# Scores ahead of the head transposes in TensorE's step of a two-layer attention kernel

### What does this kernel compute?

```python
q  = ln(fp8_linear(ln_out, wq))      # 16 heads of 128, in 8 groups of 2
k  = ln(fp8_linear(ln_out, wk));  v  = fp8_linear(ln_out, wv)     # 8 heads
qx = ln(fp8_linear(ln_out, wqx))
kx = ln(cond @ w_kv_x[:half].T);  vx = cond @ w_kv_x[half:].T
core = softmax(q @ k.T * scale) @ v
xout = softmax(qx @ kx.T * scale) @ vx
out  = fp8(concat(core, xout)) @ wproj.T
```

### What was edited?

In each step TensorE issues `scores` for unit n-3 before `transpose_heads` for unit n-2. Both helpers, their waits and their signals are as they were, and so are the other engines.

```diff
@@ -1326,12 +1326,12 @@
                 u = live(0)
                 if u is not None:
                     project(u, u % G, u // G)
+                u = live(LAG_S)
+                if u is not None:
+                    scores(u, u % G)
                 u = live(LAG_T)
                 if u is not None:
                     transpose_heads(u, u % G, prep_at(n, "T"))
-                u = live(LAG_S)
-                if u is not None:
-                    scores(u, u % G)
 
                 if n == TOKENS_AT + 2:
                     pe.wait_ge(evP_done, UNITS)
```

### What did one profiled run look like?

How to read it: one execution, slowest core, us unless ns; L and a number is a source line. 1 busy time by engine, 2 the same in 40 slices (tenths; PEclk the granted TensorE clock), 3 DMA queues, 4 the chain that set the end, 5 groups by cost and what they waited for, 6 DMA issues and landing times.

```text
span 684.1 us, 13415 instructions
## 1 busy us (share of the span) xinstructions
PE 603.5 (88%) x4105; PEld 538.8 (79%) x4105; DVE 500.7 (73%) x1506; ACT 467.2 (68%) x1450; POOL 365.6 (53%) x726
## 2 busy tenths in 40 slices
PE   1779999999999999999999875899999885199995
PEld 1568988988988898889999765677878675199995
DVE  6899999999999999999999976754454676200111
ACT  5789999999999999999999963522232462122221
POOL 1588786787877877877777616800000134712222
PEclk9999999999999999999999996999999998589998
DMA  8852000000000000000004306550000571481000
GB/s 307 313 91 34 1 2 1 2 1 2 1 2 1 2 1 3 1 1 2 2 1 170 103 1 234 187 181 1 0 1 1 202 319 35 125 226 65 16 18 16
DMA packets 17478, 45.73 MB, mean 67 GB/s; under 512 B 2518, under 2 KB 11298, under 8 KB 14976
## 3 DMA queue, kind: packets, MB, share of 16 engines
q1 hardware_dynamic: 15296, 39.63, 16.4%
q0 software_dynamic: 2112, 5.25, 3.3%
HBM read 40.13 MB, written 7.10 MB: 69 GB/s over the span
## 4 chain that ended last, share of the span: by engine, by line
PE 66%; DVE 19%; POOL 5%; ACT 4%; issue 4%; DMA 1%; POOLq 0%; SPq 0%; DVEq 0%; ACTq 0%
PE PS L1239 10%; PE PS L1366 8%; PE PS L1266 6%; PE PS L1242 6%; PE PS L1516 6%; PE PS L1384 5%; PE PS L1527 5%; PE PS L1280 5%; PE PS L1258 4%; PE PS L1289 4%; PE PS L1273 3%; DVE heads L849 2%; DVE st L842 2%; PE PS L1375 1%; DVE nmax L836 1%
## 5 line engine op out<-in xcount | busy, mean ns | idle before, releaser
L434 POOL TENSOR_TENSOR sm<-sm,consts 128x6 f32<-128x6 f32 (+3 forms) x76 | 127.4, 1676 | 6.0
L422 POOL TENSOR_TENSOR sm<-st 128x6 f32<-128x6 f32 (+3 forms) x76 | 18.2, 240 | 197.9 <-DVE st L1076 92.4
L1239 PE MATMUL PS<-WL,XQ 128*128 128x256 f32 x384 | 100.7, 298 | 10.1 <-DVE WL L827 7.9
L545 ACT ACTIVATE prob<-PS,nmax 128x128 f32<-128x128 f32 x256 | 93.9, 424 | 7.5 <-DVE nmax L836 7.4
L1239 PE MATMUL PS<-WH,XQ 128*128 128x256 f32 x384 | 95.4, 284 | 0.0
L849 DVE TENSOR_SCALAR heads<-heads,sm 128x128 f32<-128x128 f32 x320 | 87.6, 340 | 0.3 <-POOL sm L434 0.2
L1239 PEld LDWEIGHTS PS<-WL,XQ 128*128 128x128 f32 x384 | 73.8, 192 | 12.1 <-issue 8.2
L842 DVE BATCH_NORM_STATS2 st<-heads 128x6 f32<-128x128 f32 x384 | 80.0, 276 | 3.5 <-ACT heads L533 2.8
L579 ACT ACTIVATE CAT<-PS,rsm 128x128 bf16<-128x128 f32 x256 | 77.8, 454 | 5.1 <-PE PS L1280 4.7
L1239 PEld LDWEIGHTS PS<-WH,XQ 128*128 128x128 f32 x384 | 74.1, 193 | 0.0
L1266 PE MATMUL PS<-KT,QT 128*128 128x128 f32 x512 | 69.7, 280 | 4.0 <-ACT prob L545 4.0
(11 more groups left out here) (195 smaller groups left out, 1508.3 us busy)
## 6 DMA issues: line engine op xcount, KB each, us to landing
WI<-wiwo SPq DMA_DIRECT2D x8, 1024.0 KB, 8.6
WO<-wiwo SPq DMA_DIRECT2D x8, 1024.0 KB, 11.0
wraw<-wqkv SPq DMA_DIRECT2D x7, 768.0 KB, 9.6
W<-w SPq DMA_DIRECT2D x3, 1408.0 KB, 7.6
WX<-wkvx SPq DMA_DIRECT2D x8, 256.0 KB, 10.3
WP<-wproj POOLq DMA_DIRECT2D x4, 512.0 KB, 5.2
ein<-zeros SPq DMA_DIRECT2D x16, 80.6 KB, 1.9
eres<-zeros SPq DMA_DIRECT2D x16, 80.0 KB, 1.9
```

The costliest lines, as they stand in the source:

```text
L434: tt(rows(8, 1), rows(9, 1), const(0, 1), ALU.pow).then_inc(hrstd, 1)
L545: last = nc.scalar.activation(prob[:, g % 2, j], pS[:, j], ACT.Exp, bias=nmax[:, g % 2, j:j + 1], accum_out=psum_[:, g % 2, j:j + 1])
L1239: mm(pP[:, at // 512, at % 512:at % 512 + 256], XQ[:, b % 2, t, k], W[:, g, k, at:at + 256], start=(k == 0 and W is WL), stop=(k == KD - 1 ...
```

### What were the times without the change?

| what | value |
|---|---|
| median of 3 runs | 684.32 us |
| profiled execution | 685.9 us, span in the trace 684.1 us |
| mean granted TensorE clock | 0.961 |
| busy, share of the span | PE 88%, PEld 79%, DVE 73%, ACT 68%, POOL 53% |
| chain that ended last | PE 66%, DVE 19%, POOL 5%, ACT 4%, issue 4% |

### What was expected?

It took attention as bound by TensorE, VectorE and ScalarE, all some 97% busy, with a loop closing each step; 0.3 to 0.45 us over some 55 steps, taken as 20 us, gave 704 us, between 693 and 714 in 8 of 10 cases.

### Did it help?

New time over old: 1.0507, so slower.

The kernel with the new order takes 719.7 us (median of 5 runs, 716.27 to 719.77) against 683.35 us (5 runs), a ratio of 1.0507 with a 95% interval of 1.048 to 1.0535: 36 us slower. The profiled execution took 716.27 us, with a span of 714.5 us in the trace and a mean granted TensorE clock of 0.967.

What follows compares the result with a forecast made beforehand.

Steps and rivals of the forecast that it cites:

- ScalarE will wait for the queries, 0.58 us later than now and handovers on top: Attention step: queries can't start before 207.58 us, after exponentials, scores (0.89) and transposes (0.82); engine handovers come on top.
- The loop closes once per step and nothing absorbs the delay: Attention: later queries move keys, output scaling and next exponentials, which release the next scores, so the delay isn't absorbed.
- A step becomes 0.3 to 0.45 us longer, near 6.17 us: Attention: claimed growth of each step from later queries, less existing waits that vanish.
- the 0.11 us of waits that vanish: ScalarE in attention: its existing waits, 0.11 us per step on average, were to disappear.
- Over some 55 steps: Attention stage, taken as some 320 us: the step growth counted over some 55 steps gives 16 to 25 us, 20 taken.
- The earlier scores bring nothing: Attention: VectorE reads the scores only two microseconds later, behind its statistics, so earlier scores gain nothing.
- The way to the other side: Attention: ScalarE's operations shorten or hidden slack absorbs the stall, VectorE limits at 5.8 us, scores cover TensorE's waits; 682 us.

### Why the prediction had the right mechanism and too small a size

The main cause of the slowdown from 683.35 to 719.7 us: with the scores ahead, ScalarE gets the transposed queries only after the exponentials have ended and scores and transposes have both run. This closes a loop from the exponentials through scores, head transposes, copies of queries and keys, and output scaling to the next exponentials. It takes 6.17 us, and 7.08 in every eighth step, where a step took 5.80 on average. From 60 to 330 us ScalarE waits 0.63 us per step for the transposes; before it waited for none there. That the loop and not TensorE's rate sets the step is shown by four runs. With 0.7 us of TensorE's work per step left out of the new kernel the time stayed at 720.3 us. With two of the four score products moved behind the transposes, at equal work, it fell to 698.8 us. With both edits it fell to 691.9 us, and seven of eight steps took 5.72 us, the loop less the 0.45 us of two products. With the old order and the wait for the exponentials ahead of the transposes it was 688.4 us.

Point by point:

- *ScalarE will wait for the queries, 0.58 us later than now and handovers on top.* Right in kind: ScalarE waits 0.63 us by its records (26.9 us in 43 steps). The size was too small. From the end of the last exponential to the queries it was 1.13 us in the step that was read (205.87 to 207.00), and it is 2.02 us in the step shown above (220.14 to 222.16), 0.89 later. Averaged from 60 to 330 us it went from 1.34 to 2.06 us, 0.72 later.
- *The loop closes once per step and nothing absorbs the delay.* Right. In the traced step no part of the loop waits for anything outside it.
- *A step becomes 0.3 to 0.45 us longer, near 6.17 us.* This step failed: the average step grew 0.51 us, to 6.31. The terms given, 0.58 less the 0.11 us of waits that vanish, already make 0.47 without any handover, and this was rounded down with no row behind it. The handovers that were named but left out are 0.14 us (exponentials to scores) and 0.09 us (transposes to queries), and the scores held TensorE 0.97 us from a standing start instead of 0.89. Against that, ScalarE's output scaling became shorter: from its first start to the first exponential, waits left out, 1.11 us on average before and 1.00 after. The averages from 60 to 330 us add up: 0.72 later, less 0.10 of waits, less 0.11 of scaling, is 0.51, and the step there grew 0.49; the other stretches changed by 0.01 each. That seven of eight steps take the 6.17 us that was forecast is luck: that figure was meant for the average, which is 6.28 there, and it came from a sum that was shaded.
- *Over some 55 steps.* This failed too. The stage was taken to last some 320 us, though 64 units of 5.8 us make 371; the exponentials run from 38.9 to 404.6 us, into slice 24 of the page. Between the first and the last lie 63 steps, the growth over them is 32.0 us, and there is no sign of a beginning or an end that is spared. With 0.47 us and 63 steps the forecast would have been 30 us up instead of 20, at 714 us, the edge of its range.
- *The earlier scores bring nothing.* Right: from 60 to 330 us VectorE waits for no score in either trace.
- *The way to the other side: ScalarE's operations shorten, VectorE remains the limit at 5.8 us, and the time is 682 us.* The first half happened, in the output scaling, but it gave back only 0.11 us per step. The second did not: from 60 to 330 us VectorE itself waits 13 us for ScalarE's copies of the projection, where it waited 0.2 us before.
- The profiled executions differ by 30.4 us and the medians by 36. Behind the last exponential the profiled one after was 2.0 us shorter than the one before; in its last 82 us the mean granted clock was 0.98, against 0.95 in the last 84 us of the one before. The medians aren't traced, so this part of the difference is not accounted for in detail.

The Trainium skill, "Perfetto Trace Analysis", "Identifying the Most-Contended Engine", advises to find the engine with the highest occupancy and to work on that one first; for TensorE it judges by the share of the peak rate that is used and by the time of the weight loads, not by that of the matmuls. In the kernel after, from 60 to 330 us, that engine is VectorE with 249 of 270 us, ahead of ScalarE with 243; TensorE has 223 of weight loads and 248 of matmuls. No run here made VectorE's work less. But the chain that ended last, in the same stretch, has no operation of VectorE among its eleven largest shares, and VectorE waits for ScalarE's copies: the limit was a loop over TensorE and ScalarE, neither of them full. The same page, "Optimization Strategy", says that a gap that repeats on an engine which should be saturated can mean that there isn't enough SBUF or PSUM for the next tile. The trace is in keeping with that: the scores have one set of PSUM buffers, and in every step TensorE starts them 0.14 or 0.15 us after the last exponential. No run here gave them a second set.

### What carries over to other kernels?

In a software pipeline over several engines, write down each loop that an order of calls closes within one step, from the wait through every engine back to the same wait, and add starts to starts and one handover per crossing; where the sum is above the present step, expect that much more in every step, even where no engine is full: here 0.7 us less work for TensorE outside the loop changed nothing. Count the work that comes only in some steps as well; here every eighth step took 0.9 us more. Between an event on one engine and the data that this engine needs next, put only what it needs: here 0.9 us of scores that nobody was waiting for, inserted ahead of transposes that were, cost 5%. Add up the terms of the rows as they stand, count all steps of the stage, and don't shade the sum.

### What did the runs show of the hardware beyond expectation?

- Handovers between engines over a semaphore showed as 0.14 us (last exponential of ScalarE to the first scores of TensorE) and, by a modelled end, 0.09 us (last transpose to ScalarE's copy). Four score products took 0.89 to 0.90 us to the next group in 45 of the 47 groups of the kernel before, from 60 to 330 us, and 0.97 in the one group for which TensorE is shown waiting. In the kernel after, where TensorE had always stood still before them, it is 0.96 to 0.97.
- ScalarE's records became shorter while it waited in every step, with no more done in a step. From 60 to 330 us, in the kernel before and then in the kernel after (operation, count, busy us, mean ns, idle before):

```profile
L579 ACT ACTIVATE CAT<-PS,rsm 128x128 bf16<-128x128 f32 x184 | 56.2, 462 | 0.1
L553 ACT ACTIVATE QT<-PS,qaff 128x256 f32<-128x256 f32 x94 | 50.5, 624 | 0.0
```

```profile
L579 ACT ACTIVATE CAT<-PS,rsm 128x128 bf16<-128x128 f32 x172 | 49.6, 392 | 0.0
L553 ACT ACTIVATE QT<-PS,qaff 128x256 f32<-128x256 f32 x86 | 43.9, 560 | 26.9 <-PE PS L1258 26.9
```

The mean record of the queries fell from 624 to 560 ns, but their two operations took 0.90 us before and 0.91 us after from the first start to the next operation. The mean record of the scalings fell from 462 to 392 ns, and here the distance fell too: the four took 1.11 us on average before, waits left out, and 1.00 after. A mean length in the records is therefore not what an operation adds to a chain; the distance from start to start is. Why the scalings came closer together stays open.
